# Order of one attention pair: V1's copy ahead of the third exponentials, the input load behind the second graph's stack pieces

**Profile.** The page is one execution under the profiler, slowest core; times in us unless marked ns, Lnnn a source line. Parts: engine busy times, 40 slices in busy tenths (PEclk is TensorE's granted clock), DMA queues, the critical chain, the costliest instruction groups (busy, mean ns, idle before and its releaser), DMA issues.

```text
span 1426.8 us, 38122 instructions
## 1 busy us (share of the span) xinstructions
PE 1374.6 (96%) x11138; PEld 1224.8 (86%) x11139; DVE 1121.5 (79%) x2697; ACT 1007.5 (71%) x3153; POOL 444.9 (31%) x532
## 2 busy tenths in 40 slices
PE   7899999999999999999999999999979999999896
PEld 6888998998899899998989899999967888888785
DVE  4777878887887787887878788888788777777696
ACT  4676777777777777777777777777786656665496
POOL 0223233332333233333323233233343544444200
PEclk9999999999999999999999999999989999999999
DMA  6966666556666666656566666665544432222799
GB/s 190 266 143 148 156 149 143 136 136 147 155 158 158 153 154 156 143 136 136 141 149 156 151 159 157 156 149 142 152 123 134 161 129 90 89 76 75 268 405 372
DMA packets 141991, 228.24 MB, mean 160 GB/s; under 512 B 18548, under 2 KB 34932, under 8 KB 141940
## 3 DMA queue, kind: packets, MB, share of 16 engines
q1 hardware_dynamic: 133540, 211.12, 57.2%
q10 hardware_dynamic: 8400, 16.52, 3.1%
HBM read 88.10 MB, written 38.80 MB: 89 GB/s over the span
## 4 chain that ended last, share of the span: by engine, by line
PE 62%; SPq 16%; DMA 6%; ACT 6%; DVE 5%; issue 4%; ACTq 1%; POOL 0%; DVEq 0%; POOLq 0%
PE bank L51 29%; SPq L286 15%; PE out_ps L51 12%; DMA stack<-qk 5%; PE probT_ps L473 5%; ACT prob L342 3%; PE scores_ps L470 3%; PE z_even_ps L1026 2%; PE o_ps L492 2%; PE z_odd_ps L1026 2%; PE out_ps L1098 1%; DVE logits L401 1%; PE bank L533 1%; DVE qk L432 1%; DVE neg_max L406 1%
## 5 line engine op out<-in xcount | busy, mean ns | idle before, releaser
L51 PE MATMUL bank<-w_hi 128*128 128x256 f32 (+1 forms) x2560 | 562.3, 312 | 15.1 <-ACT v L366 11.0
L302 POOL TENSOR_TENSOR prob<-prob,norm 128x512 f32<-128x512 f32 x256 | 266.8, 1042 | 729.0 <-DVE norm L417 729.0
L342 ACT ACTIVATE prob<-logits,neg_max 128x128 f32<-128x128 f32 x1024 | 398.5, 392 | 120.6 <-DVE neg_max L406 119.0
L51 PEld LDWEIGHTS bank<-w_hi 128*128 128x128 f32 x2560 | 416.2, 192 | 51.6 <-issue 15.6
L51 PE MATMUL bank<-w_hi,w_lo 128*128 128x256 f32 x1024 | 290.0, 283 | 0.0
L401 DVE SCALAR_TENSOR_TENSOR logits<-scores_ps,adj 128x512 f32<-128x512 f32 x256 | 176.7, 690 | 106.5 <-PE scores_ps L470 104.8
L470 PE MATMUL scores_ps<-stack 96*128 96x128 f32 x1024 | 207.6, 290 | 15.6 <-issue 5.1
L473 PE MATMUL probT_ps<-ident,prob 128*128 128x128 f32 x1016 | 222.4, 294 | 0.0
L470 PEld LDWEIGHTS scores_ps<-stack 96*128 96x128 f32 x1024 | 200.2, 206 | 23.3 <-issue 8.7
L349 ACT ACTIVATE probT<-probT_ps 128x512 f32<-128x512 f32 x256 | 152.6, 596 | 62.2 <-PE probT_ps L473 59.6
L51 PEld LDWEIGHTS bank<-w_hi,w_lo 128*128 128x128 f32 x1024 | 196.5, 192 | 0.0
(11 more groups left out here) (149 smaller groups left out, 2304.1 us busy)
## 6 DMA issues: line engine op xcount, KB each, us to landing
stack<-qk SPq DMA_DIRECT2D x762, 128.0 KB, 2.5
x_in<-in_x SPq DMA_DIRECT2D x32, 512.0 KB, 4.7
x_res<-in_x SPq DMA_DIRECT2D x64, 256.0 KB, 2.9
x_dram<-x_res SPq DMA_DIRECT2D x64, 256.0 KB, 2.9
x_in<-x_dram SPq DMA_DIRECT2D x32, 512.0 KB, 3.7
y<-outs ACTq DMA_DIRECT2D x15, 1024.0 KB, 13.8
out_dram<-outs SPq DMA_DIRECT2D x20, 256.0 KB, 2.0
outs<-out_dram SPq DMA_DIRECT2D x5, 1024.0 KB, 12.7
```

The costliest lines, as they stand in the source:

```text
L51: last = nc.tensor.matmul(out, a, b, start=(n == 0), stop=(n == len(terms) - 1))
L302: nc.gpsimd.tensor_tensor(prob[:, slot], prob[:, slot], norm[:, slot].unsqueeze(2).to_broadcast([N, R, N]), ALU.mult).then_inc(normed, 1)
L342: last = nc.scalar.activation(prob[:, slot, r], logits[:, slot, r], ACT.Exp, bias=neg_max[:, slot, r:r + 1], accum_out=row_sum[:, slot, r: ...
```

**Old kernel.**

| what | value |
|---|---|
| time, median of three | 1428.38 us |
| profiled execution, its own time | 1428.71 us |
| span of its profile | 1426.8 us |
| TensorE matmul busy | 1374.6 us, 96% |
| VectorE / ScalarE / GpSimd busy | 1121.5 / 1007.5 / 444.9 us |
| share of the last chain on TensorE | 62% |
| share of the last chain on SyncE issuing (all of L286: 15%) | 16% |
| one exponential with its row sum on ScalarE | 392 + 189 ns |
| stack piece: count, KB, median to landing | 762, 128.0, 2.5 us |
| input load: count, KB, median to landing | 32, 512.0, 4.7 us |

**Computes.**

```python
h = jnp.maximum(_layernorm(x, axis=-1), 0.0)
x = x + _L0_gnn_ref(h, adj, adj, Wq, Wk, Wv, Wo)
...
q, k, v = split_heads(h @ Wq.T), split_heads(h @ Wk.T), split_heads(h @ Wv.T)
a = einsum('bhnd,bhmd->bhnm', q, k) * D ** -0.5 + (adj + adj)[:, None]
a = where(any(a != 0, axis=-1, keepdims=True), a, -inf)
o = einsum('bhnm,bhmd->bhnd', softmax(a), v)
x = x + merge_heads(o) @ Wo.T
```

**Modification.** On ScalarE the copy of V1 of the pair before goes ahead of the exponentials of step 2. On SyncE the load of the pair after next (X) goes behind the second graph's stack pieces (K1'). On VectorE its statistics N0 and N1 go to the end of rows 2 and 3.

```diff
     ACT_ORDER = """H1' C6' E0
                    C7' E1
-                   C0 Q0 O1' E2
-                   V1' Q1 C1 E3
+                   C0 Q0 O1' V1' E2
+                   Q1 C1 E3
                    Q2 C2 E4
...
     DVE_ORDER = """R7' L0 H1' B0
-                   N0 R0 L1 X0' B1
-                   N1 L2 R1 Q0 O1' B2
-                   R2 L3 Q1 B3
+                   R0 L1 X0' B1
+                   L2 R1 Q0 O1' N0 B2
+                   R2 L3 Q1 N1 B3
                    M R3 L4 Q2 B4
...
-    SP_ORDER = "X K1' J Z1' Y0' Z0 K0 Y1'"
+    SP_ORDER = "K1' X J Z1' Y0' Z0 K0 Y1'"
...
-             ("sp", 0): "X K1' J Z1' Y0' Z0 W K0 Y1'",
+             ("sp", 0): "K1' X J Z1' Y0' Z0 W K0 Y1'",
```

**Outcome.** The edit saved 0.83% of the run time.

The changed kernel takes 1419.23 us (median of seven runs, 1417.17 to 1428.02) against 1428.38 us before, a ratio of 0.9917 (95% interval 0.989 to 0.9945). The quotient of the two medians is 0.9936; in the experiments too it differs a little from the ratio given. The profiled execution of it is the longest of the seven, 1428.02 us, and its span of 1426.3 us shows no gain by itself; the place of the gain is read from landmarks inside it.

What follows compares the result with a forecast made beforehand. The prediction took TensorE, almost without a break in the attention pairs, to be held up by its waits for ScalarE's late V1 copy, 11.0 us. Its sum was 1428.4 - 11 = 1417 us, range 1411 to 1427.

Steps and rivals of the forecast that it cites:

- the 11.0 us: TensorE's third query/key projection of a row waits for V1, 11.0 us over 13 rows; nearly all should go.
- The landing: The second graph's stack pieces start 0.6 us earlier, no longer share with the load, and land about 3 us earlier.
- V1's place: On ScalarE, V1's copy no longer stands behind the third step's exponentials, 2.3 us.
- acts twice on the chain: V1 no longer waits behind 2.3 us of exponentials, and the stack pieces land about 3 us earlier.
- 2.3 us of exponentials: ScalarE's third-step exponentials ahead of V1's copy, taken as 4 x (392 + 189 ns) = 2.3 us.
- The late load: The moved input load starts near 467 and lands near 472 us, about when VectorE reaches its statistics; little wait.
- The slack: Between GpSimd's end of scaling step 3 and TensorE's taking it, 1.9 us, of which 1.4 us would be used.
- the way to 1439 us: Moved statistics wait for late input; the softmax chain overruns its slack by 0.7 us in some 31 rows; slower chance 0.10.

**Why the prediction was right, and where a step of it was wrong.**

The main cause of the gain is that the 512 KB input load no longer stands ahead of the second graph's twelve stack pieces, the 128 KB transfers that gather queries and keys for the scores. With the load and its statistics moved and the copy of V1 (the second graph's values) left where it was, the kernel took 1417.98 us and with the whole change 1417.18 us on the same chip, where the kernel before took 1432.94. With the load left in front but only half its bytes, and the statistics in their old rows, the slowest piece landed in 3.6 us and ScalarE waited 1.2 us in all for the pieces; on the same chip, with the whole load in front and only V1 moved, it was 4.7 and 38.7 us, and in the trace of the kernel before 5.5 and 37.2 us. So the load's bytes made the pieces late. The statistics moved alone, with the whole load still in front, were not run.

**The size was right, in part by luck.** The forecast took the 11.0 us for which TensorE's matmuls wait for V1 as what there is to gain: 1417 us, in a range of 1411 to 1427, against 1419.23 measured, a gain of 9.2 us. In the changed kernel that wait is gone, TensorE has no idle time between 200 and 1000 us, and a pair takes 32.12 us for 32.53. It can't go much lower by this road: TensorE's work of a pair is then back to back. The sum holds because the waits for V1 were all of TensorE's idle time there (7.7 us from 200 to 1000 us), whichever step ends them. That it came within 2 us is luck too: against the kernel before on the two chips of later runs, moving the load and its statistics gained 4.2 us (1421.26 to 1417.02) and the whole change 15.8 us (1432.94 to 1417.18).

**The landing was right.** The forecast put the pieces about 3 us earlier; the slowest landing from 200 to 1000 us went from 5.5 to 2.5 us. By the Trainium skill's page "DMA: Bandwidth & Descriptors", section "Queues, rings and completion order", each DMA engine consumes descriptors in ring order. The traces fit that: a piece that followed the load took up to 5.5 us to land, and with the load behind the pieces none took more than 2.5.

**The step that failed is V1's place.** The forecast said that the change acts twice on the chain, once because V1 no longer stands behind 2.3 us of exponentials. With that reordering alone, the wait for V1 did fall to 0.7 us and the kernel took 1425.57 us for 1421.26 on that chip, slower by 0.39% (0.18 to 0.6; 0.30% by the medians). Together with the load it gave nothing that shows. The wait for V1 was only where a loop reached TensorE, and the loop closes elsewhere: pieces land, ScalarE copies the first query/key projection and runs the exponentials, ScalarE and VectorE alternate until the fourth projection is split in its two parts, and the next pieces are issued. In the chain of the kernel with V1 moved alone, V1's copy of 0.60 us stands in that loop, between the copy of the output's high part and the exponentials, and TensorE waits 6.0 us for stack pieces instead. That the copy is in the loop is shown; how much of the 4.3 us lost it makes is not, for there is no trace of the kernel before from that chip.

The 2.3 us were also too long. They add up 4 x (392 + 189) ns, but these instructions overlap: in the kernel before, the first exponential of this step starts at 473.67 and V1's copy behind the fourth at 475.20, 1.5 us later.

```profile
473.67 0.40 ACT L342 ACTIVATE prob<-logits,neg_max 128x128 f32<-128x128 f32 x1
...
475.20 0.58 ACT L366 ACTIVATE v<-bank 128x512 f32<-128x512 f32 x1
```

**The late load was judged rightly.** The forecast had the moved load land near 472 us, about when VectorE comes to its statistics. Issued at 466.24, it lands 3.5 us later at the median, near 469.7, and the statistics start at 470.81 with no wait before them. With the load moved but the statistics in their old rows, the kernel took 1604.02 us, 182.8 us over the kernel before, so moving them is what makes the later load possible.

**The slack was used less than feared.** The forecast had 1.4 of 1.9 us taken up between GpSimd's scaling of step 3 and TensorE's use of it; in the pairs read 0.8 us were, and 1.15 remain. So the way to 1439 us, by which the probabilities would come too late for TensorE, did not open.

**What to carry to other kernels.**

Where an engine waits, ask whether the wait lies on a loop that returns every iteration, and follow that loop all the way round; a copy moved forward to end the wait can come to stand in the loop, as V1's copy did (1425.57 us for 1421.26). A bulk load on the queue of small transfers that the next step needs is paid in their landing: put it behind them, and move its first reader as far as the load moved, or the reader's engine stands (here VectorE, 6.4 us in one pair).

**What the runs showed of the hardware that was not expected.**

With the load moved but the statistics in their old rows, TensorE stood idle for 4.46 us in one pair. Its granted clock was then 0.50, the 1.2 GHz level, in every microsecond from 431 to 437 and 0.69 in the next, though it worked again from 431.5 on; before the wait it was 1.00. In the five pairs that follow it was 0.50 to 0.72 over the same 6 us. A pair was 6.3 us longer than in the changed kernel, with a mean wait of 4.3 us; the lower clock is the likely rest, not measured by itself.

The kernel before took 1428.38, 1421.26 and 1432.94 us in three sets of runs. The kernels with the whole load behind the pieces took 1419.23, 1417.02, 1417.18 and 1417.98 us. A likely reason is that the loop through the landing of the pieces follows small differences in DMA time, and TensorE's own work does not; no run shows it by itself.
